# A one-core MLP, local and global attention kernel: a linear product, two reciprocals, one copy and the projection's sine product in new places

## The chip, the cores and the metric

The kernel runs on 1 core of one Trainium2 chip. A core has TensorE (PE, matrix products into PSUM), VectorE (DVE), ScalarE (ACT), GpSimd (POOL) and SyncE (SP, whose queue issues the transfers here); each works through its own list of instructions, and semaphores order them across engines. The metric is the device time of one execution in microseconds (us), lower is better.

## The reference

The reference is a "macaron" block on x of 4 batches, 1024 tokens and 128 features. LN is a layer norm without parameters, all in float32:

```python
x = x + 0.5 * ffn(LN(x))
x = x + attention(LN(x))
x = x + 0.5 * ffn(LN(x))
```

`ffn` has two layers (DEPTH), the same weights in both of its uses. Each layer shifts half of the features by one token, projects to q, k and v (8 heads of 64), normalises q and k and turns them with scaled rotary tables, takes softmax attention over windows of 64 tokens and the window before, projects back and adds; then, shifted again and layer-normed, an MLP of two hidden products of 341 columns, `h = (a + b1) * gelu(g + b1')`, one product back, and adds. `attention` is causal attention over all 1024 tokens with 16 heads of 8, q and k turned by plain rotary tables (`t1*cos - t2*sin`, `t1*sin + t2*cos`).

## The kernel before

**Stages.** The program runs in this order: load and norm, a windowed stage (`ffn`), a norm, the global projection, the global attention, a norm, the windowed stage again, store. All arrays between stages stay in SBUF except q and k of the global attention, which go through DRAM.

**The windowed stage.** `steps` calls `step` once for each of 16 tiles (2 layers of 8 tiles of 128 tokens, all 4 batches), and two times more to drain. In each layer tiles 0, 1 and 7 are unrolled and tiles 2 to 6 are a hardware loop, in which a semaphore's due value is worked out from registers. A step is a software pipeline over three tiles: tile0 (projection, norms, rotation, scores, probabilities), tile1 (one behind: output product `wo`, layer norm) and tile2 (two behind: MLP). It has four slots, s = 0 to 3, one for each batch. The order of the work on each engine is written out by hand as the calls in the four `for s in range(B)` loops of the five engines' programs (PE from line 853, DVE from 1214, ACT from 1511, POOL from 1621; SP's queue in its own `step`).

PE's slot s: `project_qk` (L716) and `project_v` (L706) of batch s, `weigh_values` (L796), `turn_qk` (L743) of the slot before, then by slot `gate` (L809), `linear` (L816), `out_mlp` (L826) or `mean` (L844), then `scores`, `turn_probs` (L780), and at the slot's end `gate(2)`, `linear(2)`, `out_attention` (L836) or `variance` (L851). `scores` of slots 0 and 1 begins with two mask products (L761), the second of which waits for the copy of kT; `scores` of slots 2 and 3 begins with a product of nothing (L755) that waits for the copy of kT as well; the 32 score products are L766. In slot 1 `linear(1)` stands behind the scores. In slot 3 the first half of `turn_probs` stands ahead of them.

DVE's slot s: `sum_exponentials` (L1091) and `reciprocals` (L1100) of the batch two slots back, `squares` (L1113, the sum of squared q and k), `normalise` (L1122), `maxima` (L1150), `rope_cosines` (L1132), `rope_sum` (L1141), and by slot `keep_values` (L1108, slot 1), `gated` (L1159), `layer_out` (L1180, L1186, L1191), `attention_out` (L1202), `scale_centred` (L1212). The reciprocal stands right behind its sum in slots 1 and 2; in slots 0 and 3 `squares` stands between, in slot 3 `attention_out` too.

ACT's slot s: `squares` (L1432), `keep_values` (L1415, slots 0, 2, 3), `keep_outputs` (L1424, the copy into oT), `keep_qk` (L1449 qT, L1453 kT), `inverse_norms` (L1439 logarithm, L1441), `gelu` (L1492) in slot 0, `keep_probs` (L1463), `deviation` (L1506, L1509), `exponentials` (L1475). In slot 1 `keep_qk` stands ahead of `keep_outputs`. POOL scales the probabilities by the reciprocals (L1630), multiplies by the sine table (L1643), and adds for k (L1649).

**PSUM banks.** The four banks of `psr` are given out in turn by the list `JOBS`; a job waits until the job four places before it has been read (`bank_free`). The places that matter here:

```python
JOBS = [("v", 0), ("o2", 0), ("qkt", 0), ("qkt", 1), ("g", 0), ("g", 1), ("pt", 0), ("pt", 1), ("g", 2),
        ("v", 1), ("o2", 1), ("qkt", 2), ("qkt", 3), ("a", 0), ("a", 1), ("pt", 2), ("pt", 3), ("a", 2),
        ("v", 2), ("o2", 2), ("qkt", 4), ("qkt", 5), ("w2", 0), ("pt", 4), ("pt", 5), ("wo", 0), ...
```

`gate(0)`, job ("g", 0), so waits for the copy of ("v", 0); `linear(1)`, job ("a", 1), waits for the copy of ("o2", 1).

**The global projection.** Eight blocks of 512 tokens. For each, PE makes q and k (L918, four matmul records for the two products), the same with swapped rows for the sine part (L922) and v (L926). DVE multiplies by the cosine and sine tables (L1262), POOL adds the two (L1656), and the sum is split into three bfloat16 parts: ACT rounds the first (L1555), DVE subtracts it (L1279), ACT rounds the second (L1550), DVE subtracts it for the third (L1285). DVE copies v (L1269). SP stores each block's parts (L603, L605) and, behind blocks 1, 3 and 7, waits for the stores and loads stacks of heads (L609, L619, L621). There are four buffers of parts; a block's first part waits for the store of the block four before it. Then DVE clears the accumulators in PSUM (L1293) and the global attention's maxima begin.

Of the kernel before, what the change touches and what calls it, by code (L numbers as in the profile page):

```python
# [9 lines left out]
ALU = mybir.AluOpType  # L10
# [54 lines left out]
def program(nc, x, wqkv, qkscale, wo, w1, w2, cols, rope_cos, rope_sin, bandmask, identb_d, identf_d,  # L65
            gw, g_cos, g_sin, causal, stack_ones, out):
    ctx = ExitStack()
    with ctx:
# [65 lines left out]
        def slots(t):  # L134
# [10 lines left out]
                 for t in (qT[:].rearrange("p b j q -> p (b j q)"), oT[:].rearrange("p j b q -> p (j b q)"),  # L145
                           o_all[:, 0:3 * CW], o_all[:, 3 * CW:6 * CW])]
        resid = [t.rearrange("p (a t) -> p a t", a=2) for t in (sqk[:], o_all[:, 6 * CW:8 * CW])]
# [3 lines left out]
        def pT(kt, heads, lo, hi):  # L151
# [106 lines left out]
        grot = sem("grot")  # L258
# [37 lines left out]
            "vector": [v_sb[1], hs_ready, ss_red, qkn_done, t1_done, rot_done, max_done,  # L296
                       esum_done, rsum_done, y1_done, hn_done, glu_done, yo_done],
            "scalar": [rn_log, rn_done, sq_done, qkt_sb, pt_sb, o2_sb, v_sb[0], v_sb[2], v_sb[3], exp_done, seed_done, hq_done, lnv_done, rstd_done,
# [363 lines left out]
        def _(pe):  # L662
# [38 lines left out]
            def step(cur):  # L701
# [151 lines left out]
                for s in range(B):  # L853
                    if tile0 is not None:
                        project_qk(s)
                        project_v(s)
                    weigh_values(s)
                    turn_qk(s)
                    if s == 0:
                        gate(0)  # L860
                        gate(1)
                    if s == 1:
                        linear(0)
                    if s == 2:
                        out_mlp()
                    if s == 3:
                        mean()
                    if s == 3:
                        turn_probs(s, (0,))
                    scores(s)  # L870
                    if s == 1:
                        linear(1)
                    turn_probs(s, (1,) if s == 3 else (0, 1))
                    if s == 0:
                        gate(2)
                    if s == 1:
                        linear(2)
                    if s == 2:
                        out_attention()
                    if s == 3:  # L880
                        variance()
                    turn_result(s)
# [31 lines left out]
            for n in range(2 * B):  # L914
                z = y_in[:, n // 2, 1 + n % 2 * CW:1 + (n % 2 + 1) * CW]
                upto(pe, grot, 2 * n - 1)
# [3 lines left out]
                upto(pe, grot, 2 * n)  # L920
                for j in range(2):
                    last = pe.matmul(ps_s[:, j, :], gw_s[:, 2 + j, :], z, start=True, stop=True)  # L922
# [8 lines left out]
            pe.wait_ge(grot, 4 * B)  # L931
# [102 lines left out]
        def _(dve):  # L1034
# [48 lines left out]
            def step(cur):  # L1083
# [130 lines left out]
                for s in range(B):  # L1214
                    if s == 1:
                        keep_values(s)
                    if s != 2:
                        sum_exponentials(s)
                    if s == 1:
                        reciprocals(s)  # L1220
# [6 lines left out]
                    if s != 1:  # L1227
                        reciprocals(s)
# [29 lines left out]
            def rotated(n, dst, src, tab, part):  # L1258

                dve.wait_ge(gqk_ps, 2 * n + part + 1)  # L1260
                upto(dve, gp1, n - 1)
                dve.tensor_tensor(v3(dst, n % 2), src[:], tab[:, n % 2 * CW:(n % 2 + 1) * CW].unsqueeze(1).broadcast_to([P, 2, CW]),  # L1262
                                  ALU.mult).then_inc(grot, 1)

            def keep_projected_values(n):

                b, u = divmod(n, 2)
                dve.wait_ge(gv_ps, n + 1)
                dve.tensor_scalar(  # L1269
                    v_all[:, b * S:(b + 1) * S].rearrange("p (h t d) -> p t h d", h=GH, t=NT)[:, 4 * u:4 * u + 4, :, :],  # L1270
                    psr[:, u, :].rearrange("p (t h d) -> p t h d", t=4, d=GD), 1.0, None, ALU.mult).then_inc(gv_sb, 1)

            for n in range(2 * B + 1):
                if n < 2 * B:
                    rotated(n, t1, ps_qk, gcos, 0)
                if n > 0:
                    dve.wait_ge(gp1, n)
                    upto(dve, gp2, n - 2)
                    dve.tensor_tensor(resid[(n - 1) % 2], v3(t1, (n - 1) % 2), parts[(n - 1) % 4][:, :, 0, :],  # L1279
                                      ALU.subtract).then_inc(gr1, 1)  # L1280
                if n < 2 * B:
                    rotated(n, t2, ps_s, gsin, 1)
                if n > 0:
                    dve.wait_ge(gp2, n)
                    dve.tensor_tensor(parts[(n - 1) % 4][:, :, 2, :], resid[(n - 1) % 2], parts[(n - 1) % 4][:, :, 1, :],  # L1285
                                      ALU.subtract).then_inc(gp3, 1)
                if n < 2 * B:
                    keep_projected_values(n)
# [3 lines left out]
            dve.wait_ge(grot, 4 * B)  # L1292
# [89 lines left out]
        def _(act):  # L1382
# [24 lines left out]
            def step(cur):  # L1407
# [103 lines left out]
                for s in range(B):  # L1511
                    squares(s)
                    if s == 2:
                        seed_scores(2)
                    if s != 1:
                        keep_values(s)
                        keep_outputs(s)
# [29 lines left out]
            for n in range(2 * B + 1):  # L1547
# [3 lines left out]
                if n < 2 * B:  # L1551
                    act.wait_ge(gsum, n + 1)
# [45 lines left out]
        def _(pool):  # L1598
# [55 lines left out]
            for n in range(2 * B):  # L1654
                pool.wait_ge(grot, 2 * n + 2)
                pool.tensor_tensor(t1[:, n % 2, :], t1[:, n % 2, :], t2[:, n % 2, :], ALU.add).then_inc(gsum, 1)  # L1656
# [91 lines left out]
```

## Time and profile before

| | us |
|---|---|
| median of 3 runs | 2209.67 |
| lowest and highest run | 2209.65, 2211.58 |
| the profiled execution | 2213.67 |
| its span in the trace | 2211.8 |

The profile is of one execution, and every duration quoted comes from it; its own time is 4.0 us over the runs' median, and 1.87 us of it lie outside the span. In the rows further down a timeline line begins with the start (us from the span's start) and the duration; PE is TensorE's products, PEld its weight loads. Records of one line that follow each other are merged ("x8"). Products in the PE are pipelined, so the next record can start before a duration ends.

### The profile page before, as it was taken

How to read it: one execution, taken by the hardware profiler on the slowest of the kernel's cores; microseconds unless marked ns; L12 is line 12 of the kernel's file. 1: busy time of each engine (PE TensorE's matmuls, PEld its weight loads, DVE VectorE, ACT ScalarE, POOL GpSimd, SP SyncE). 2: the span in 40 equal slices, each digit the busy share in tenths (PEclk: the TensorE clock that was granted, in tenths of full speed). 3: DMA queues.
4: the chain of work that ended last, by engine and by line, in shares of the span. 5: the costliest groups of instructions: out<-in, count | busy, mean ns of one | idle time of the engine just before them, and what ended most of it. 6: DMA issues, size and time to landing. Idle time of an engine off the chain costs nothing.

```text
span 2211.8 us, 46094 instructions
## 1 busy us (share of the span) xinstructions
PE 2033.4 (92%) x16760; PEld 1071.1 (48%) x16760; DVE 1624.8 (73%) x1854; ACT 1510.0 (68%) x3226; POOL 905.9 (41%) x864
## 2 busy tenths in 40 slices
PE   7899999999999776999999999878999999999997
PEld 3555555555555332343434334235555555555553
DVE  4888888888888367666676666347888888888884
ACT  4787778778777441665666666657877787787773
POOL 3666656656665131000000000017666666566651
PEclk9999999999999895999999999899999999999998
DMA  4111111111111123011101010011111111111111
GB/s 136 27 25 24 24 24 45 31 35 24 24 24 25 34 79 102 23 35 33 41 27 45 23 44 24 1 36 28 25 24 24 24 46 30 34 24 24 24 25 46
DMA packets 56876, 76.91 MB, mean 35 GB/s; under 512 B 9389, under 2 KB 28673, under 8 KB 56741
## 3 DMA queue, kind: packets, MB, share of 16 engines
q1 hardware_dynamic: 56741, 75.10, 12.8%
q8 instruction: 86, 1.41, 0.3%
q14 instruction: 49, 0.40, 0.1%
HBM read 31.50 MB, written 9.10 MB: 18 GB/s over the span
## 4 chain that ended last, share of the span: by engine, by line
PE 54%; issue 15%; ACT 14%; DVE 10%; POOL 5%; DVEq 0%; DMA 0%; ACTq 0%; POOLq 0%; SPq 0%
PE ps L984 7%; PE psr L947 6%; PE ps L968 6%; ACT pr L1475 6%; PE ps L766 5%; PE psr L809 4%; PE psr L826 4%; PE psr L780 4%; PE ps L716 3%; DVE t L1132 3%; PE psr L816 2%; POOL t L1649 2%; ACT L1533 2%; PE psr L796 2%; POOL pr L1630 2%
## 5 line engine op out<-in xcount | busy, mean ns | idle before, releaser
L1303 DVE TENSOR_REDUCE nm<-psr 128x1 f32<-128x640 f32 (+6 forms) x352 | 353.0, 1027 | 141.4 <-PE psr L948 140.1
L1630 POOL TENSOR_TENSOR pr<-pr,psum_e 128x512 f32<-128x512 f32 x256 | 260.7, 1039 | 317.8 <-DVE psum_e L1100 317.6
L1643 POOL TENSOR_TENSOR t<-qkn,rope_n 128x512 f32<-128x512 f32 x256 | 333.6, 1324 | 84.8 <-DVE qkn L1122 84.5
L1475 ACT ACTIVATE pr<-ps,nmax 128x128 f32<-128x128 f32 x1024 | 277.5, 386 | 18.9 <-DVE nmax L1150 18.3
L1649 POOL TENSOR_TENSOR t<-t 128x512 f32<-128x512 f32 x128 | 204.5, 1597 | 157.4 <-DVE t L1132 155.6
L1463 ACT ACTIVATE prT<-psr 128x512 f32<-128x512 f32 x256 | 143.1, 597 | 182.6 <-PE psr L780 182.6
L1566 ACT ACTIVATE y_in<-ps 128x512 f32<-128x512 f32 x308 | 177.6, 597 | 130.3 <-PE ps L971 109.5
L716 PE MATMUL ps<-wqkv_s,hs 128*128 128x512 f32 x512 | 249.7, 611 | 15.5 <-DVE qkn L1122 6.8
L1566 ACT ACTIVATE t<-ps 128x512 f32<-128x512 f32 (+2 forms) x290 | 144.9, 530 | 114.7 <-PE ps L971 79.5
L1666 POOL COPY gel<-y_att 128x256 f32<-128x256 f32 x16 | 6.3, 400 | 528.3 <-PE ps L984 528.2
L1150 DVE TENSOR_REDUCE nmax<-ps 128x8 f32<-128x1024 f32 x128 | 156.4, 1222 | 87.2 <-PE ps L766 87.2
L1132 DVE TENSOR_TENSOR t<-qkn,rope_n 128x1024 f32<-128x1024 f32 x128 | 217.8, 1701 | 0.1
L1122 DVE SCALAR_TENSOR_TENSOR qkn<-rn,ps 128x1024 f32<-128x1024 f32 x128 | 156.2, 1220 | 70.1 <-ACT rn L1441 70.1
L1091 DVE TENSOR_REDUCE psum_e<-pr 128x8 f32<-128x1024 f32 x128 | 155.3, 1213 | 51.2 <-ACT pr L1475 51.0
L1432 ACT ACTIVATE sqk<-ps 128x1024 f32<-128x1024 f32 x128 | 135.6, 1059 | 59.1 <-PE ps L716 59.1
L780 PE MATMUL psr<-identf,pr 128*128 128x128 f32 x1024 | 150.2, 286 | 21.9 <-POOL pr L1630 21.9
L716 PEld LDWEIGHTS ps<-wqkv_s,hs 128*128 128x128 f32 x512 | 98.7, 196 | 141.5 <-issue 129.7
L1113 DVE TENSOR_REDUCE ss<-sqk 128x16 f32<-128x1024 f32 x128 | 154.0, 1203 | 13.7 <-ACT sqk L1432 12.8
L780 PEld LDWEIGHTS psr<-identf,pr 128*128 128x128 f32 x1024 | 114.6, 144 | 82.3 <-POOL pr L1630 53.5
L796 PEld LDWEIGHTS psr<-prT,vprev 128*64 128x64 f32 x2048 | 104.3, 138 | 99.0 <-issue 99.0
L743 PE MATMUL psr<-identf,t 128*128 128x128 f32 x1024 | 141.9, 280 | 9.0 <-DVE t L1141 4.3
L766 PE MATMUL ps<-kT,qT 64*64 64x128 f32 x4096 | 143.5, 278 | 0.0
(186 smaller groups left out, 4130.2 us busy)
## 6 DMA issues: line engine op xcount, KB each, us to landing
vprev<-vown SPq DMA_DIRECT2D x260, 128.0 KB, 2.2
prT<-scratch_q SPq DMA_DIRECT2D x24, 144.0 KB
pr<-scratch_k SPq DMA_DIRECT2D x24, 144.0 KB
wqkv_s<-wqkv SPq DMA_DIRECT2D x4, 768.0 KB, 4.5
qkn<-scratch_q SPq DMA_DIRECT2D x20, 144.0 KB
vown<-scratch_k SPq DMA_DIRECT2D x20, 144.0 KB
oT<-scratch_q SPq DMA_DIRECT2D x20, 144.0 KB
qT<-scratch_k SPq DMA_DIRECT2D x20, 144.0 KB
```

The source lines that it names most:

```text
L716: last = pe.matmul(ps_qk[:, j, :], hs[:, s, :], wqkv_s[:, j * INNER:(j + 1) * INNER], start=True, stop=True)
L766: last = pe.matmul(ps_s[w * 64:(w + 1) * 64, i, j * P:(j + 1) * P], qT[i * 64:(i + 1) * 64, b, j, w * 64:(w + 1) * 64], kT[i * 64:(i + 1) ...
L780: last = pe.transpose(bank("pt", 2 * s + h)[:, i * P:(i + 1) * P], pr[:, b % 2, 4 * h + i, :], identf[:])
L1122: dve.scalar_tensor_tensor(out=qkn[:, u, :].rearrange("p (h d) -> p h d", d=FD), in0=rn[:].unsqueeze(2).broadcast_to([P, 2 * FH, FD]), sca ...
L1132: dve.tensor_tensor(t1[:, u, :].rearrange("p (a h d) -> p a h d", a=2, d=FD), qkn[:, u, :].rearrange("p (a h d) -> p a h d", a=2, d=FD), r ...
L1150: dve.tensor_reduce(nmax[:, b % 2, :], ps_s[:].rearrange("p a (u k) -> p (a u) k", k=P), axis=AX, op=ALU.max, negate=True).then_inc(max_do ...
L1303: dve.tensor_reduce(nm[:, g % 2, heads[0]:heads[0] + len(heads), t], where[:, :, 0:(t + 1) * P] if 2 <= t < 4 else flat, axis=AX, op=ALU.m ...
L1475: last = act.activation(pr[:, u, j, :], ps_s[:, j // 4, (j % 4) * P:(j % 4 + 1) * P], ACT.Exp, bias=nmax[:, u, j:j + 1])
L1566: act.activation(pT(kt, heads, lo, hi), exp_slot(("exp", g, k))[:, 0:len(heads) * (hi - lo)].rearrange("p (c n) -> p c n", c=len(heads)), ...
L1630: pool.tensor_tensor(half, half, psum_e[:, b % 2, 1, 4 * h:4 * h + 4].unsqueeze(2).broadcast_to([P, 4, P]), ALU.mult).then_inc(p_norm.sem, 1)
L1643: pool.tensor_tensor(dst, src, tab, ALU.mult).then_inc(t2_done.sem, 1)
L1649: pool.tensor_tensor(t1[:, u, INNER:], t1[:, u, INNER:], t2[:, u, INNER:], ALU.add).then_inc(rotk_done.sem, 1)
```

## The change

In the windowed stage `linear(1)` moves to right behind `linear(0)`, ahead of the slot's mask products and scores; slot 3's `turn_probs` moves as a whole behind the scores; DVE's `reciprocals` stands right behind `sum_exponentials` in all slots; and the copy of slot 0's values goes from ACT to DVE, at the start of its slot.

In the projection the sine product is written back into the PSUM bank that holds the swapped product, which alternates between two pairs of banks. DVE adds it to the cosine product (the new `turned_sum`) in place of POOL. The subtraction that gives the third part goes from DVE to POOL, and the copy of v from DVE to ACT. The semaphore `grot` gives way to `gcosd` (cosine product done), `gsind` and `gsum`.

```diff
+        def turned_bank(n):
+            return (ps_s[:], psr[:, 2:4, :])[n % 2]
...
@@ tensor, step
                     if s == 1:
                         linear(0)
+                        linear(1)
...
-                    if s == 3:
-                        turn_probs(s, (0,))
                     scores(s)
-                    if s == 1:
-                        linear(1)
-                    turn_probs(s, (1,) if s == 3 else (0, 1))
+                    turn_probs(s)
@@ tensor, projection
-                upto(pe, grot, 2 * n - 1)
+                upto(pe, gcosd, n)
...
-                upto(pe, grot, 2 * n)
+                upto(pe, gsum, n - 1)
                 for j in range(2):
-                    last = pe.matmul(ps_s[:, j, :], gw_s[:, 2 + j, :], z, start=True, stop=True)
+                    last = pe.matmul(turned_bank(n)[:, j, :], gw_s[:, 2 + j, :], z, start=True, stop=True)
@@ vector, step
-                    if s == 1:
+                    if s < 2:
                         keep_values(s)
                     if s != 2:
                         sum_exponentials(s)
-                    if s == 1:
                         reciprocals(s)
                     if s == 3:
                         attention_out()
...
                     if s == 2:
                         sum_exponentials(s)
-                    if s != 1:
                         reciprocals(s)
@@ vector, projection
+            def times_cosine(n):
+                dve.wait_ge(gqk_ps, 2 * n + 1)
+                upto(dve, gp1, n - 1)
+                upto(dve, gr1, n - 1)
+                dve.tensor_tensor(v3(t1, n % 2), ps_qk[:], table(gcos, n), ALU.mult).then_inc(gcosd, 1)
+            def times_sine(n):
+                dve.wait_ge(gqk_ps, 2 * n + 2)
+                dve.tensor_tensor(turned_bank(n), turned_bank(n), table(gsin, n), ALU.mult).then_inc(gsind, 1)
+            def turned_sum(n):
+                dve.wait_ge(gcosd, n + 1)
+                dve.wait_ge(gsind, n + 1)
+                dve.tensor_tensor(v3(t1, n % 2), turned_bank(n), v3(t1, n % 2), ALU.add).then_inc(gsum, 1)
+            def residual(n):
+                dve.wait_ge(gp1, n + 1)
+                dve.wait_ge(gsum, n + 1)
+                upto(dve, gp3, n - 1)
+                dve.tensor_tensor(resid[n % 2], v3(t1, n % 2), parts[n % 4][:, :, 0, :], ALU.subtract).then_inc(gr1, 1)
             for n in range(2 * B + 1):
                 if n < 2 * B:
-                    rotated(n, t1, ps_qk, gcos, 0)
+                    times_cosine(n)
                 if n > 0:
...
+                    residual(n - 1)
                 if n < 2 * B:
...
+                    times_sine(n)
+                    turned_sum(n)
@@ scalar, step
+                    if s >= 2:
+                        keep_values(s)
                     if s != 1:
-                        keep_values(s)
                         keep_outputs(s)
@@ scalar, projection
                 if n < 2 * B:
+                    b, u = divmod(n, 2)
+                    act.wait_ge(gv_ps, n + 1)
+                    act.activation(v_all[...], psr[:, u, :]..., ACT.Copy).then_inc(gv_sb, 1)
                     act.wait_ge(gsum, n + 1)
@@ gpsimd, projection
-                pool.wait_ge(grot, 2 * n + 2)
-                pool.tensor_tensor(t1[:, n % 2, :], t1[:, n % 2, :], t2[:, n % 2, :], ALU.add).then_inc(gsum, 1)
+                pool.wait_ge(gr1, n + 1)
+                pool.wait_ge(gp2, n + 1)
+                pool.tensor_tensor(parts[n % 4][:, :, 2, :], resid[n % 2], parts[n % 4][:, :, 1, :], ALU.subtract).then_inc(gp3, 1)
```

## Rows read from the trace of the kernel before

**Rows 1.** Part 1 of the page: busy time of each engine.

```profile
PE 2033.4 (92%) x16760; PEld 1071.1 (48%) x16760; DVE 1624.8 (73%) x1854; ACT 1510.0 (68%) x3226; POOL 905.9 (41%) x864
```

**Rows 2.** Windows, two tiles: us; busy PE, PEld, DVE, ACT, POOL (count); PEclk, DMA, GB/s.

```profile
204.59:247.62 43.03, 41.86 (x380) 24.23 (x381) 35.79 (x39) 34.13 (x78) 26.77 (x26) 1.00 0.11 24
333.69:376.47 42.78, 41.82 (x380) 24.16 (x381) 35.70 (x39) 34.13 (x78) 26.79 (x26) 1.00 0.18 47
```

**Rows 3.** Timeline, PE, two tiles: start us, us, line, operation, count, [idle before, releaser].

```profile
204.59 1.95 PE L809 MATMUL psr<-hn,w_s 128*128 128x512 f32 x4 [0.31 <-ACT vown L1415]
...
216.04 0.39 PE L761 MATMUL ps<-mask,identb 128*128 128x512 bf16 x1 [0.39 <-ACT kT L1453]
...
220.42 1.88 PE L716 MATMUL ps<-wqkv_s,hs 128*128 128x512 f32 x4
...
239.49 0.66 PE L780 MATMUL psr<-identf,pr 128*128 128x128 f32 x4 [0.33 <-POOL pr L1630]
...
241.60 1.02 PE L851 MATMUL psr<-hq,ones 128*128 128x512 f32 x2
...
244.18 1.02 PE L706 MATMUL psr<-wqkv_s,hs 128*128 128x512 f32 x2
...
413.25 1.02 PE L851 MATMUL psr<-hq,ones 128*128 128x512 f32 x2
```

**Rows 4.** One line, POOL: count, min/median/max ns, first and last start.

```profile
L1656 POOL TENSOR_TENSOR t<-t x8: 2352/3352/3356, 793.5 to 840.9; 128x1024 f32<-128x1024 f32 x8
```

**Rows 5.** Timeline of the projection, all engines.

```profile
792.89 1.88 PE L918 MATMUL ps<-y_in,wqkv_s 128*128 128x512 f32 x4
...
797.22 1.88 PE L918 MATMUL ps<-y_in,wqkv_s 128*128 128x512 f32 x4
...
802.80 1.06 ACT L1555 ACTIVATE oT<-t 128x1024 bf16<-128x1024 f32 x1 [3.51 <-POOL t L1656]
...
803.89 1.23 DVE L1279 TENSOR_TENSOR y_mid<-t,oT 128x1024 f32<-128x1024 f32 x1 [1.61 <-ACT oT L1555]
...
807.98 1.22 DVE L1262 TENSOR_TENSOR t<-ps,gel 128x1024 f32<-128x1024 f32 x1
...
829.68 0.27 SPq L609 DMA_DIRECT2D vown<-stack_ones  x1
...
849.27 0.91 DVE L1293 MEMSET ps<- 128x1024 f32 x1 [0.34 <-DVE y_mid L1285]
```

**Rows 6.** Timeline, ACT, the same two tiles.

```profile
205.69 0.40 ACT L1439 ACTIVATE lnss<-ss,tiny 128x16 f32<-128x16 f32 x1
...
215.31 0.67 ACT L1453 ACTIVATE kT<-psr 128x512 f32<-128x512 f32 x1
215.79 0.68 ACT L1424 ACTIVATE oT<-psr 128x512 f32<-128x512 f32 x1
...
239.17 0.59 ACT L1453 ACTIVATE kT<-psr 128x512 f32<-128x512 f32 x1
...
410.82 0.59 ACT L1453 ACTIVATE kT<-psr 128x512 f32<-128x512 f32 x1
```

**Rows 7.** Timeline, DVE, the looped tile.

```profile
203.07 1.22 DVE L1091 TENSOR_REDUCE psum_e<-pr 128x8 f32<-128x1024 f32 x1 [0.56 <-ACT pr L1475]
...
214.13 1.22 DVE L1091 TENSOR_REDUCE psum_e<-pr 128x8 f32<-128x1024 f32 x1 [0.84 <-ACT pr L1475]
...
215.59 1.17 DVE L1113 TENSOR_REDUCE ss<-sqk 128x16 f32<-128x1024 f32 x1
...
230.36 1.67 DVE L1132 TENSOR_TENSOR t<-qkn,rope_n 128x1024 f32<-128x1024 f32 x1
...
234.32 1.21 DVE L1091 TENSOR_REDUCE psum_e<-pr 128x8 f32<-128x1024 f32 x1
235.56 1.39 DVE L1202 TENSOR_TENSOR y_att<-psr,y_in 64x512 f32 x2
```

**Rows 8.** Timeline, POOL, the looped tile.

```profile
228.46 2.49 POOL L1643 TENSOR_TENSOR t<-qkn,rope_n 128x512 f32<-128x512 f32 x2
```

## What the change is expected to do to the time

> **What bounds the kernel now.** I read the totals first: TensorE is busy 92% of the span, no other engine over 73% [rows 1]. Then the busy time by stretches: a looped tile of the windowed attention takes 43.03 us, an unrolled one 42.78, with TensorE busy 41.9 and 41.8 of them at the full clock [rows 2]. TensorE's work and a few holes in it make up the tile, and the reader should see which engine ends each hole [rows 3]: 0.31 us ahead of the first gate product (ScalarE's copy of the first slot's values), 0.39 ahead of the second mask product in slot 1 (ScalarE's copy of kT), 0.33 ahead of the turned probabilities in slot 3 (GpSimd's scaling). The three tile edits aim at these holes. The global projection is another regime: its eight blocks follow each other as GpSimd's sums do, 840.9 - 793.5 = 47.4 for seven, 6.8 each [rows 4], while TensorE's block takes 797.22 - 792.89 = 4.33 [rows 5].
>
> **First slot's values to VectorE.** The copy goes in front of VectorE's first exponential sum, which waits 0.56 for ScalarE anyway [rows 7]. The value product of the next tile ends at 244.18 + 1.02 = 245.20 [rows 3]; the sum of that tile is due at 203.07 + 43.03 = 246.10. The copy has 512 columns, at most 0.7 by the 1.2 of 1024 [rows 5], so it fits with 0.2 to spare and costs nothing; without that cover it would cost the part that sticks out. The first hole closes. But the loop over the tile gains nothing: ScalarE has no idle time between its exponentials and its slot-1 copies, and the relief is lost at once. Its logarithm at 205.69 [rows 6] needs the squares' sum, and a reciprocal between a sum and the squares' sum makes the step from start to start 215.59 - 214.13 = 1.46 [rows 7]: in slot 0 that sum now ends at 203.07 + 1.46 + 1.17 = 205.70, just when ScalarE used to begin.
>
> **Second linear product ahead of mask and scores.** Its PSUM bank (place 14 of JOBS, bank 2) was last used by o2 of slot 1 (place 10), which ScalarE releases with the oT copy, at 215.79 + 0.68 = 216.47, after kT at 215.98 [rows 6]. Before, that was hidden behind mask and scores. Now TensorE waits for it, until 216.53 with the 0.06 that kT's release took (the mask product began at 216.04), 0.49 later than the old wait and with the same work behind it. A small stall of the third linear product (0.1 to 0.2 between these rows' steps) goes. So slot 2's projection starts some 0.4 after 220.42 [rows 3]. What hides this: in slot 2 VectorE's cosine product starts at 230.36 and ends at 232.03, 1.08 after GpSimd's products end (228.46 + 2.49 = 230.95) [rows 7, 8]. It waits for GpSimd, whose time is set by the chain of VectorE and ScalarE, so scores that come 0.4 later move nothing behind it. If that cover is gone, 0.4 per tile is lost.
>
> **Slot 3: both halves of the probabilities behind the scores, the reciprocal ahead.** The reciprocal now precedes the output sum and the squares' sum: a step of 1.46 instead of 235.56 - 234.32 = 1.24, so 0.22 more [rows 7]. GpSimd's scaling comes over 2 us earlier and nobody waits for it. What is late next is kT: ScalarE ends it at 239.17 + 0.59 = 239.76 [rows 6], now 239.98, and TensorE can begin the scores at 240.04 where it began the turns at 239.49 [rows 3]. Turns and scores took 241.60 - 239.49 = 2.11, and take that in the new order too, so the variance product starts at 242.15, 0.55 after 241.60. Deviation, exponentials and the next tile's projection follow it. In an unrolled tile the same sum is 410.82 + 0.59 + 0.22 + 0.06 + 2.11 = 413.80 against 413.25 [rows 3, 6]; slot 2 may come a little later there, as its work has fewer stalls to swallow: I take 0.6. In slot 0 the earlier reciprocal frees nothing that is waited for; in slots 1 and 2 nothing is moved.
>
> Thirty tiles have this slot 3 with work all around it: 15 in each of the two stages, 10 of them looped. Sum: 20 x 0.55 + 10 x 0.6 = **+17.0 us**. Bounds: 0.35 each (a reciprocal that costs no more than 0.02) is +10.5; with slot 1's 0.4 uncovered in the 28 tiles that have linear products, +28.
>
> **The projection.** Removed: GpSimd's sum (shortest 2.35, median 3.35 [rows 4]) between two VectorE products. Added: VectorE's sum of PSUM and SBUF. Moved: the values' copy to ScalarE, the third part's subtraction to GpSimd. A block's chain is now: from a sum's end ScalarE's first part, 1.06 and its release, 1.10 (VectorE's next cosine product runs beside it), then residual, sine product and sum at 1.22 to 1.23 each, as the PSUM product and the SBUF difference [rows 5]: 4.8. No row has a VectorE product that writes PSUM; the clearing of PSUM takes 0.91 for the same 1024 columns, the nearest product 1.22 [rows 5]: I take 1.22. TensorE's 4.33, ScalarE's two parts and copy (2 x 1.06 + about 0.65) and GpSimd's 2.35 lie beside it. The first sum ends 1.22 after 793.5, at 794.7; seven blocks on it is 828.3; then first part 1.06, residual 1.22, second part 1.06, GpSimd 2.35 and 0.4 of releases: 834.4 for the clearing that stood at 849.27 [rows 5]. **-14.9 us**. On SP's queue the second block's stores and all behind them move some 2 us ahead; the last first part reuses a buffer whose store was on its way until 829.68 [rows 5], so about 827.5, just before it is due at 828.3. A miss costs 1 to 2.
>
> The Trainium skill's page "VectorE: DVE Perf Modes", in its section on the TRN2 errata, charges an operation that reads PSUM 62 cycles (an estimate of 0.065 us) more than one on SBUF alone. By it the eight sums would cost 0.5 us more than above. The trace disagrees: 1.22 with PSUM, 1.23 without [rows 5].
>
> **Sum.** The profiled execution took 2213.67, 1.87 of it outside its span; +17.0 - 14.9 = +2.1 makes it 2215.8. The runs' median is 2209.67, 4.0 lower, so I forecast 2211.8. About 0.2% (4.4 us) is what a measurement can tell from no change.
>
> **Rivals.**
> - Slower, by GpSimd's subtraction in the projection. It starts 1.15 after a residual's end (the second part, and a release), and the next residual is due at 3.5. At 2.35 it is just done. At 3.35 it ends at 4.5, and VectorE's residual, which reads two SBUF tensors as the cosine product does that waited for GpSimd [rows 7, 8], starts 1.0 later in six blocks: +6, 2217.8. It decides from 2.35 on. For it: the median of the eight GpSimd sums [rows 4]. Against: the next residual comes after GpSimd, so nothing of that kind runs beside it. The Trainium skill's page "SBUF — State Buffer", section "Who interferes with whom", has the rule: of such a pair, the later waits for the whole of the earlier. By that rule, the trace agrees.
> - Slower, by slot 1: the 0.4 is not absorbed in slot 2: 28 x 0.4 = 11, 2223. For: TensorE is the busiest engine [rows 1]. Against: the cosine product ends with GpSimd.
> - Faster: the closed hole of slot 0 counts in full, 28 x 0.31 = 8.7: 2203.1. For: TensorE has that hole in every tile [rows 3]. Against: ScalarE's full row of work behind it.
> - That the second product fills no hole is in the forecast itself: there the change does not do what its place suggests.
>
> **Chances.** Forecast 0.51, GpSimd 0.18, slot 1 0.13, slot 0's hole 0.18. The forecast's own range is 2205 to 2217, of which 0.40 lies within 0.2%, 0.06 under and 0.05 over. So faster 0.24, same 0.40, slower 0.36. Range 2201 to 2221: it holds the forecast, the GpSimd rival with a miss of the stores, the hole of slot 0 with half of the lower bound, and the nearer part of slot 1's.
>
> **What would show it.** In the tile: no hole ahead of the first gate product; over 1 us ahead of the second linear product, ended by ScalarE's oT; in slot 3 a hole of 0.6 to 1.1 ended by kT; periods of 43.6 (looped) and 43.4. In the projection: 4.8 from one residual to the next, and the clearing some 15 us earlier against the projection's start. The forecast is wrong if the tile's period stays at 43.0, if blocks are over 5.2 apart, or if VectorE's residual is seen to wait for GpSimd.

## The result, and the profile after

The changed kernel's median is 2216.14 us in 19 runs, the kernel's before 2211.58 in 19 runs beside it: a ratio of 1.0025, 95% interval 1.0016 to 1.0034, which is 3.5 to 7.5 us slower. That is just over the 0.2% that the prediction took as the least a measurement can tell from no change, and the interval begins below it. The sum in the prediction was +2.1. The profiled execution took 2221.6, its span 2219.7.

Part 1 of the page of the changed kernel (answers to [rows 1]):

```profile
PE 2021.3 (91%) x16760; PEld 1072.2 (48%) x16760; DVE 1604.9 (72%) x1878; ACT 1492.4 (67%) x3202; POOL 926.3 (42%) x864
```

Windows of two tiles, a looped and an unrolled one, from first gate product to first gate product (answers to [rows 2]):

```profile
209.18:252.63 43.45, 41.26 (x382) 24.16 (x381) 35.29 (x40) 33.42 (x77) 27.83 (x26) 1.00 0.11 24
339.52:382.97 43.45, 41.17 (x383) 24.17 (x382) 35.13 (x40) 33.44 (x77) 27.72 (x26) 1.00 0.17 46
```

By the profile TensorE is busy 0.6 us less in each tile than in [rows 2], and the tile is longer: 43.45 for 43.03 and 43.45 for 42.78. Its time went into two waits. TensorE's timeline in the looped tile (answers to [rows 3]; lines of the changed kernel are numbered 2 to 12 higher):

```profile
209.18 1.88 PE L814 MATMUL psr<-hn,w_s 128*128 128x512 f32 x4
...
221.39 1.12 PE L821 MATMUL psr<-hn,w_s 128*128 128x512 f32 x2 [1.34 <-ACT oT L1430]
...
225.70 1.88 PE L721 MATMUL ps<-wqkv_s,hs 128*128 128x512 f32 x4
...
230.38 2.74 PE L831 MATMUL psr<-act_t,w_s 128*128 128x512 f32 x6
232.97 0.17 PE L760 MATMUL ps<-nothing,identb 128*128 128x2 bf16 x1
233.06 1.10 PE L771 MATMUL ps<-kT,qT 64*64 64x128 f32 x32
234.10 1.09 PE L785 MATMUL psr<-identf,pr 128*128 128x128 f32 x8
235.03 3.60 PE L841 MATMUL psr<-oT,wo_s 128*128 128x512 f32 x8
238.46 1.88 PE L721 MATMUL ps<-wqkv_s,hs 128*128 128x512 f32 x4
...
245.02 0.18 PE L760 MATMUL ps<-nothing,identb 128*128 128x2 bf16 x1 [0.85 <-ACT kT L1459]
...
247.09 1.02 PE L856 MATMUL psr<-hq,ones 128*128 128x512 f32 x2
```

The hole ahead of the first gate product (L814) is gone. The second linear product (L821) waits 1.34 for ScalarE's oT, and in slot 3 the product of nothing (L760) waits 0.85 for kT. The waits of TensorE over the whole span say the same of all tiles (engine, line, waited for: us in total, times, longest), here after and then before:

```profile
PE psr L821 <- ACT oT L1430: 42.2, 30, 2.6
PE ps L760 <- ACT kT L1459: 40.8, 36, 2.4
```

```profile
PE psr L780 <- POOL pr L1630: 21.9, 34, 1.6
PE ps L761 <- ACT kT L1453: 14.2, 34, 0.6
PE psr L809 <- ACT vown L1415: 8.3, 27, 0.3
```

What was 44 us of waits at three places is 83 at two. All five places together, with the smaller waits that each of them has in the other kernel, go from 55 to 87.

The projection of the changed kernel, all engines (answers to [rows 5]):

```profile
797.10 1.96 PE L920 MATMUL ps<-y_in,wqkv_s 128*128 128x512 f32 x4 [2.69 <-DVE y_in L1070]
...
807.01 2.14 POOL L1668 TENSOR_TENSOR qT<-sqk,qT 128x1024 bf16<-128x1024 f32 x1 [60.87 <-ACT qT L1557]
807.03 1.23 DVE L1278 TENSOR_TENSOR t<-psr,t 128x1024 f32<-128x1024 f32 x1
...
811.85 1.22 DVE L1278 TENSOR_TENSOR t<-ps,t 128x1024 f32<-128x1024 f32 x1
...
825.49 0.56 SPq L608 DMA_DIRECT2D scratch_q<-y_mid  x1
...
834.10 1.06 ACT L1566 ACTIVATE y_mid<-t 128x1024 bf16<-128x1024 f32 x1 [2.65 <-DMA scratch_k<-y_mid]
...
844.93 0.91 DVE L1299 MEMSET ps<- 128x1024 f32 x1 [3.69 <-POOL y_mid L1668]
```

The sums of VectorE (L1278) follow each other every 4.82, GpSimd's subtraction (L1668) takes 2.14 and nothing of VectorE waits for it between blocks. Two waits are left in this stretch: ScalarE's first part of the seventh block waits, idle for 2.65 where the other blocks have 0.93, for a store, and the clearing (L1299) waits 3.69 for GpSimd's last third part. From the first product to the clearing it takes 844.93 - 797.10 = 47.83; before, it took 849.27 - 786.80 = 62.47 [rows 5].

The span, cut at the first projection of each windowed stage, its first and last W2 product (`out_mlp`; up to the first one the pipeline fills), the projection's first product, the clearing and the start of the second norm:

| us | before | after |
|---|---|---|
| load and norm | 34.74 | 37.06 |
| first windowed stage: fill, then tiles to the last W2 | 104.48 + 622.89 | 106.39 + 628.97 |
| drain and norm | 24.69 | 24.68 |
| projection to the clearing | 62.47 | 47.83 |
| global attention | 604.58 | 604.75 |
| norm | 20.52 | 22.92 |
| second windowed stage: fill, then tiles | 102.12 + 625.79 | 105.39 + 632.24 |
| drain, store | 9.52 | 9.47 |

The tiles give 6.08 + 6.45 = +12.5, the projection gives back 14.6. The load and the norm, +4.7 together, come at two lengths in the profiles below too. The load, ahead of all changed code, takes 34.6 to 35.3 or 36.9 to 37.7, without a pattern. The norm takes 20.5 or 22.4 to 23.0; where it is long the granted clock is 0.87 to 0.88 in it, where it is short 0.98 to 0.99. It is short in all six kernels with the old projection and long in five of the eight with the new one, so some of its 2.4 may come with the change; no run settles that.

### The profile page after: what moved, and what is told of

It is laid out like the page before. It is cut to its first block, busy times and chain, and to the rows that moved or that the text cites. A ratio compares the mean times of both kernels' runs of the same rounds, so it can differ in the third digit from the quotient of the medians.

```text
span 2219.7 us, 46106 instructions
## 1 busy us (share of the span) xinstructions
PE 2021.3 (91%) x16760; PEld 1072.2 (48%) x16760; DVE 1604.9 (72%) x1878; ACT 1492.4 (67%) x3202; POOL 926.3 (42%) x864
## 4 chain that ended last, share of the span: by engine, by line
PE 51%; ACT 19%; DVE 16%; issue 10%; POOL 2%; DMA 1%; SPq 1%; DVEq 0%; ACTq 0%; POOLq 0%
PE ps L986 7%; PE psr L949 6%; PE ps L970 6%; ACT pr L1481 5%; PE ps L771 4%; PE psr L831 4%; PE psr L785 3%; DVE ss L1115 3%; DVE psum_e L1093 3%; PE ps L721 3%; PE psr L821 3%; ACT gel L1498 2%; DVE t L1134 2%; ACT L1540 2%; PE psr L801 2%
## 5 line engine op out<-in xcount | busy, mean ns | idle before, releaser
L1654 POOL TENSOR_TENSOR t<-qkn,rope_n 128x512 f32<-128x512 f32 x256 | 360.4, 1429 | 196.1 <-DVE qkn L1124 196.1
L1134 DVE TENSOR_TENSOR t<-qkn,rope_n 128x1024 f32<-128x1024 f32 x128 | 186.5, 1457 | 0.1
L821 PE MATMUL psr<-hn,w_s 128*128 128x512 f32 (+1 forms) x192 | 103.5, 623 | 42.2 <-ACT oT L1430 42.2
```

The costliest lines, as they stand in the source:

```text
L1134: dve.tensor_tensor(t1[:, u, :].rearrange("p (a h d) -> p a h d", a=2, d=FD), qkn[:, u, :].rearrange("p (a h d) -> p a h d", a=2, d=FD), r ...
L1654: pool.tensor_tensor(dst, src, tab, ALU.mult).then_inc(t2_done.sem, 1)
```

## The experiments

Twelve kernels ran, each beside the kernel before on the same chip. The tile is read in each from the same five marks of TensorE: first gate product, projections of slots 1, 2 and 3, variance product. This table, of one looped tile of the first stage (that of [rows 2] in the kernel before), is what the readings rest on; the last column is an unrolled tile, the second of the first stage's three in a row.

| us | gate to slot 1 | to slot 2 | to slot 3 | to variance | to next gate | looped tile | unrolled |
|---|---|---|---|---|---|---|---|
| before | 5.13 | 10.70 | 13.03 | 8.15 | 6.02 | 43.03 | 42.80 |
| linear_only | 5.14 | 11.11 | 12.76 | 8.13 | 6.02 | 43.16 | 43.17 |
| turns_only | 5.14 | 10.69 | 13.04 | 8.46 | 6.02 | 43.35 | 43.17 |
| values_only | 5.06 | 10.75 | 13.03 | 8.16 | 5.54 | 42.54 | 42.24 |
| values_recip3 | 5.07 | 10.77 | 13.04 | 8.26 | 5.54 | 42.68 | 42.48 |
| values_recip | 5.18 | 10.94 | 13.04 | 8.26 | 5.54 | 42.96 | 42.69 |
| after_no_recip | 5.07 | 11.16 | 12.76 | 8.40 | 5.54 | 42.93 | 43.00 |
| after_no_linear | 5.18 | 10.94 | 13.04 | 8.70 | 5.54 | 43.40 | 43.10 |
| after | 5.17 | 11.35 | 12.76 | 8.63 | 5.54 | 43.45 | 43.45 |

In the second layer the looped tiles are longer in every kernel, 43.64 before and 44.06 after, by the same +0.42. All 28 periods from first gate product to first gate product (14 in each stage) add up, against the kernel before, to +5.6 in linear_only, +8.7 in turns_only, -11.7 in values_only, -0.8 in values_recip, 0.0 in after_no_recip, +9.6 in after_no_linear and +13.4 in after. So the changed kernel's tiles lose nothing without the reciprocals of slots 0 and 3, and 13.4 with them.

### The projection alone (proj_only)

The windowed stage's loops as before; the projection's part of the diff whole.

> The kernel before with the projection's part of the change alone. Forecast's theory: parts add up, so the projection alone gives what the changed kernel's trace shows from the projection's first product to the clearing of the accumulators, 47.83 us where it was 62.47: -14.6 us, ratio 0.9934, with the tile periods of before (43.04 looped, 42.7 to 42.8 unrolled). Rival: the earlier clearing is taken back in the global attention (the loads of the first heads' stacks or the stores would end last there), and less than half is left, -7 or less, ratio 0.9968 or more.

Measured: 2200.43, ratio 0.995 (0.9932 to 0.9967). From first product to clearing 47.51, tiles 43.04 as before. So the projection's part keeps its gain through the global attention (604.65 behind the clearing, 604.58 before). The median gives some 10.5 less, between the forecast's 14.6 and the rival's 7. Its size in the traces must be read at one clock. In the five other kernels with the old projection the same stretch takes 62.47 (linear_only, turns_only, values_recip) or 60.75 (values_only, values_recip3). The first 3 us of the projection, in windows of before and of values_only:

```profile
786.80:789.80 3.00, 3.00 (x5) 1.38 (x6) 0.14 (x1) 0.00 (x0) 0.00 (x0) 0.67 0.00 0
```

```profile
781.26:784.26 3.00, 3.00 (x7) 1.40 (x8) 0.94 (x1) 0.00 (x0) 0.00 (x0) 1.00 0.00 0
```

The 0.67 is a mix of the two levels, 1.2 and 2.4 GHz; ahead of it TensorE had done the same in both, the norm's products and 2.69 of waiting for the norm. With it the projection's first products take longer (2.76 for the first four in before, 1.96 in values_only), and the stretch is 1.72 longer. The profile of before has the low clock there, those of the changed kernel and proj_only have the full one; after_no_linear has the new projection at the low clock and takes 49.63. At equal clock the change is 47.83 - 60.75 = **-12.9** (49.63 - 62.47 = -12.8).

### The second linear product alone (linear_only)

```diff
                         linear(0)
+                        linear(1)
...
                     scores(s)
-                    if s == 1:
-                        linear(1)
```

> The kernel before with the second linear product alone moved ahead of the mask products and scores of slot 1. Forecast's theory: TensorE waits over 1 us for ScalarE's copy of the weighed values, slot 2 starts some 0.4 later, and that is swallowed in slot 2, as VectorE's cosine product there waits for GpSimd: looped period 43.04, ratio 1.000. Rival: slot 2 does not swallow it, 0.4 in each of 28 tiles: +11, ratio 1.005, looped period 43.4.

Measured: 2214.34, ratio 1.0018 (1.0007 to 1.0029). Between the two: the stall moves slot 2 by 11.11 - 10.70 = 0.41, as forecast, and slot 2 swallows 13.03 - 12.76 = 0.27 of it in a looped tile. In an unrolled one it swallows 0.20 of 0.68, and slot 3 another 0.12. TensorE's timeline of it:

```profile
216.07 1.12 PE L816 MATMUL psr<-hn,w_s 128*128 128x512 f32 x2 [1.10 <-ACT oT L1423]
...
220.38 1.88 PE L716 MATMUL ps<-wqkv_s,hs 128*128 128x512 f32 x4
...
233.14 1.88 PE L716 MATMUL ps<-wqkv_s,hs 128*128 128x512 f32 x4
```

### Slot 3's turned probabilities alone (turns_only)

```diff
-                    if s == 3:
-                        turn_probs(s, (0,))
                     scores(s)
-                    turn_probs(s, (1,) if s == 3 else (0, 1))
+                    turn_probs(s)
```

> The kernel before with slot 3's turned probabilities moved whole behind the scores, the reciprocals where they were. Forecast's theory: the scores begin 0.06 behind the copy of kT, turns and scores take the same 2.11, so the variance product comes 0.33 later and the tile with it: looped period 43.37, 30 x 0.33 = +10, ratio 1.0045, a hole of about 0.65 ahead of the product of nothing in slot 3. Rival: the stall is swallowed before the next tile's slot 3, as the values' hole ahead of the first gate product shrinks by as much: period within 0.1 of 43.04, ratio 1.000 to 1.001.

Measured: 2222.93, ratio 1.0049 (1.0031 to 1.0066). The forecast's theory holds to 0.02: slot 3 is 0.31 longer and the looped period 43.35, with this wait in TensorE's timeline:

```profile
244.11 0.18 PE L755 MATMUL ps<-nothing,identb 128*128 128x2 bf16 x1 [0.68 <-ACT kT L1451]
```

### The first slot's values alone, and with the reciprocals (values_only, values_recip, values_recip3)

```diff
@@ vector, step
-                    if s == 1:
+                    if s < 2:
                         keep_values(s)
@@ scalar, step
+                    if s >= 2:
+                        keep_values(s)
                     if s != 1:
-                        keep_values(s)
                         keep_outputs(s)
```

> The kernel before with slot 0's copy of the values on VectorE alone, ahead of its exponential sum. Forecast's theory: the hole ahead of the first gate product closes, but ScalarE's logarithm still waits for the sum of squares, and the tile's period stays at 43.04: ratio 1.000. Rival: the closed hole counts in full, 0.31 in each of 28 tiles: -8.7, ratio 0.996, looped period 42.73.

Measured: 2199.89, ratio 0.9955 (0.9937 to 0.9972), looped period 42.54. The rival, and more than its 0.31: the variance-to-gate stretch is 0.48 shorter, and nothing of it is lost behind.

values_recip adds the reciprocals in slots 0 and 3 right behind their sums, values_recip3 in slot 3 alone (its first test is `s in (1, 3)`, its second `s in (0, 2)`):

```diff
                     if s != 2:
                         sum_exponentials(s)
-                    if s == 1:
                         reciprocals(s)
...
                     if s == 2:
                         sum_exponentials(s)
-                    if s != 1:
                         reciprocals(s)
```

> The kernel before with two parts: slot 0's copy of the values on VectorE, and every reciprocal right behind its sum. Alone the copy took 0.49 from each tile (42.55 looped). Theory now: in slot 0 the reciprocal puts VectorE's sum of squares, and so ScalarE's logarithm, some 0.3 later, now that ScalarE waits for it: looped period 42.8 to 42.9, ratio 0.997 to 0.998. Rival, the forecast's own step: the reciprocal takes back all of the relief, period 43.0 to 43.1, ratio 1.000. Second rival: a reciprocal of 0.2 hides beside other work, period 42.55, ratio 0.9955.

> The kernel before with slot 0's copy of the values on VectorE, and the reciprocal ahead of the sum of squares in slot 3 alone. With the reciprocals of both slots early the looped period was 42.97, with neither 42.55. Theory, from the timelines of these two: slot 3 costs 0.1 (kT 0.24 later, of which the scores feel 0.07), slot 0 the other 0.3: looped period 42.65. Rival, the forecast's own price: 0.22 in slot 3, period 42.77.

Measured: values_recip 2211.05, ratio 0.9997 (0.9988 to 1.0007), period 42.96, so nearer its rival than its theory; values_recip3 2205.32, ratio 0.9984 (0.9974 to 0.9993), period 42.68, as its theory had it. The reciprocals cost 0.42 of the 0.49 that the copy gave: 0.10 in slot 3 and 0.31 in slots 0 and 1, the latter through ScalarE. Its timeline, values_only and then values_recip:

```profile
199.72 0.63 ACT L1509 ACTIVATE rstd<-hq 128x512 f32<-128x512 f32 x1
...
204.11 0.68 ACT L1453 ACTIVATE kT<-psr 128x512 f32<-128x512 f32 x1
204.83 0.31 ACT L1439 ACTIVATE lnss<-ss,tiny 128x16 f32<-128x16 f32 x1
...
210.81 2.17 ACT L1475 ACTIVATE pr<-ps,nmax 128x128 f32<-128x128 f32 x8
```

```profile
201.61 0.63 ACT L1507 ACTIVATE rstd<-hq 128x512 f32<-128x512 f32 x1
...
206.00 0.68 ACT L1451 ACTIVATE kT<-psr 128x512 f32<-128x512 f32 x1
207.01 0.31 ACT L1437 ACTIVATE lnss<-ss,tiny 128x16 f32<-128x16 f32 x1 [0.33 <-DVE ss L1113]
...
212.99 2.18 ACT L1473 ACTIVATE pr<-ps,nmax 128x128 f32<-128x128 f32 x8
```

Without the reciprocal the logarithm follows kT at once; with it ScalarE is idle for 0.33 until VectorE's sum of squares. From the deviation's end part (L1509, L1507) to the exponentials of slot 0 it is 11.09 and 11.38.

### The change without one of its parts (after_no_recip, after_no_linear)

The first undoes the last diff above in the changed kernel, the second this one:

```diff
                         linear(0)
-                        linear(1)
...
                     scores(s)
+                    if s == 1:
+                        linear(1)
```

> The changed kernel with the reciprocals of slots 0 and 3 back behind the sum of squares, all else of the change kept. Theory now: the copy (-0.49), the turns (+0.32) and the linear product (+0.13) of the single runs add up and the reciprocals are the remaining 0.47 of the changed kernel's +0.43: looped period 42.9 to 43.1, ratio to the kernel before 0.993 to 0.995 by the projection. Rival: the remainder comes from the linear product, which stalls longer (1.34 instead of 1.10) when the copy is on VectorE: looped period 43.2 or more, ratio 0.997 or more.

> The changed kernel with the second linear product back behind the scores of slot 1, all else of the change kept. Forecast's theory: the linear product's stall is swallowed in slot 2, so the looped period stays at 43.45. Theory now: alone it cost 0.13 in looped and 0.38 in unrolled tiles, and it does the same here: looped 43.3, unrolled 43.05 to 43.1, and 2 x (10 x 0.13 + 4 x 0.38) = 5.6 us less than the changed kernel, ratio 1.000 to the kernel before. Rival: with the copy on VectorE the stall is 1.34 instead of 1.10 long and counts for more, looped 43.1 or less, ratio 0.998.

Measured: after_no_recip 2204.91, ratio 0.9971 (0.996 to 0.9981), looped period 42.93; after_no_linear 2213.25, ratio 1.0018 (1.0008 to 1.0027), looped 43.40, unrolled 43.10. The looped period of after_no_recip is as expected, its ratio is not. That of after_no_linear was expected at 43.3, and the product counts for less there than alone. The reciprocals are 43.45 - 42.93 = 0.52 of the changed kernel's tile, 0.10 and 0.19 in slots 0 and 1, 0.23 in slot 3, where the scores now wait for kT with nothing ahead of them. The linear product costs the change 0.05 in looped and 0.35 in unrolled tiles. After_no_recip took some 6 us more than its periods and the projection give (20 x -0.1, 10 x 0.2, -12.9: ratio 0.994). About 3 of it is the fill of the second stage, 105.3 where before had 102.1; the rest is open.

### A faster kernel (proj_values, proj_values_early, proj_values_clear, proj_values_split)

proj_values keeps the two parts that were faster alone. The other three move two waits that the projection still has:

```diff
-            dve.wait_ge(gp3, 2 * B)
             dve.memset(acc[:], 0.0).then_inc(zero_done, 1)
...
             def finish(g, half):
+                if g == 0 and half == 0:
+                    dve.wait_ge(gp3, 2 * B)
```

and, in SyncE's queue, early (below) stores blocks 2 and 3 ahead of the first heads' loads, split has two of the four heads' loads between these stores and two behind, clear leaves the queue as it was:

```diff
                 store_parts(n)
-                if n in (1, 3):
-                    for k in (n - 1, n):
-                        sp.wait_ge(gparts_out[k], 64)
-                    load_ones(n // 2)
-                    load_stacks(n // 2)
+                if n == 3:
+                    for d in range(2):
+                        for k in (2 * d, 2 * d + 1):
+                            sp.wait_ge(gparts_out[k], 64)
+                        load_ones(d)
+                        load_stacks(d)
```

> The kernel before with the two parts that were faster alone, the projection and slot 0's copy of the values on VectorE. They lie in different stages, so theory: they add up, 0.995 x 0.9955 = 0.9905, looped period 42.55, clearing some 48 us behind the projection's first product. Rival: the two do not add, as something else sets the end of a stage (a load, the clock): ratio over 0.993.

> As the projection-and-values kernel, and two waits that the changed projection still has are moved: VectorE's wait for the last third part stands ahead of its first write to those buffers, in the global attention, in place of ahead of the clearing (3.69 idle there in the changed kernel); and SyncE stores blocks 2 and 3 before it loads the first heads' stacks (1.7 of ScalarE's first part in block 7). Theory: both are on the path, 3.7 + 1.7 = 5.4 less than the kernel without them, ratio to before 0.988, clearing some 42.5 behind the projection's first product. Rival: the maxima that follow wait for the loads of the heads' stacks, or the loads of the third group come late, and under 2 us is left: ratio 0.990.

> As the projection-and-values kernel with VectorE's wait for the last third part alone moved out of the way of the clearing; SyncE's queue as in the changed kernel, so ScalarE's first part of block 7 waits for a store again (1.7 to 2.0). Theory: the clearing comes 3.5 earlier, some 44 behind the projection's first product, and the stacks are there in time, so the stretch behind it keeps 604.7: ratio 0.990. Rival: VectorE's clearing was not on the path, as TensorE's products or the loads end last: the stretch behind the clearing grows by as much, ratio 0.9917.

> As the projection-and-values kernel with VectorE's wait for the last third part moved out of the way of the clearing, and SyncE's queue in another order than in the early kernel: store of block 2, two of the first four heads' stacks, store of block 3, the other two stacks, then the next four heads. In the early kernel TensorE's first maxima waited 7.40 for the loads, until 827.73, and 2 us of the clearing's gain were given back. Theory: with the first stacks issued some 2 us earlier the loads no longer end last, ScalarE's first part of block 7 doesn't wait either, and the stretch from clearing to the second norm is back at 604.5 to 605 with the clearing 42.5 to 43 behind the projection's first product: 2 us less than the early kernel, ratio 0.9875. Rival: the transfers take their time whatever the order; the store of block 3 or the stacks are late again, ratio 0.9885 or more.

| | median | ratio (interval) | first product to clearing | clearing to second norm |
|---|---|---|---|---|
| proj_values | 2192.54 | 0.9917 (0.9903 to 0.9931) | 48.18 | 604.70 |
| early | 2185.33 | 0.9885 (0.987 to 0.99) | 42.64 | 606.78 |
| clear | 2187.59 | 0.9898 (0.9879 to 0.9918) | 45.65, low clock | 604.39 |
| split | 2189.49 | 0.9913 (0.9899 to 0.9927) | 44.33, low clock | 604.98 |

The two parts add up: looped period 42.55, 48.18 to the clearing, and an interval that holds the product of the two alone, 0.9905. The low clock costs 1.7 in this stretch: ScalarE's first part of the first block starts 6.30 behind the first product at the full clock, 8.00 at the low one. Less that, clear reaches the clearing after 43.95 and split after 42.6. So both waits were on the path. The 48.18 - 43.95 = 4.23 of clear are 0.75 of a shorter wait for the store (2.25 idle, 3.00 in proj_values) and 3.48 of the wait for GpSimd (0.21 idle ahead of the clearing, 3.69 in proj_values); in early and split ScalarE waits for no store. Early gave 2.1 back: TensorE's first maxima waited for the loads until 1 us behind the clearing; in split that wait ends ahead of the clearing (823.24). Rows of TensorE (early, split) and of ScalarE and VectorE (clear):

```profile
827.73 0.27 PE L953 MATMUL psr<-pr,prT 72*128 72x128 bf16 x1 [7.40 <-DMA pr<-scratch_k]
```

```profile
822.83 0.27 PE L958 MATMUL psr<-pr,prT 72*128 72x128 bf16 x1 [6.02 <-DMA pr<-scratch_k]
```

```profile
819.25 1.06 ACT L1572 ACTIVATE y_mid<-t 128x1024 bf16<-128x1024 f32 x1 [2.25 <-DMA scratch_k<-y_mid]
...
826.59 0.91 DVE L1303 MEMSET ps<- 128x1024 f32 x1 [0.21 <-issue]
```

By the two stretches split (42.6 + 605.0) is ahead of clear (648.3) and early (649.4); by the medians it is last, and its expected 0.9875 was missed. In the profiles its second windowed stage, which the moved waits do not touch, takes 8.9 more from first projection to last W2 product than clear's, its first stage 2.6 less. The intervals overlap, so which of the three is best stays open; all three beat both kernels, by over 1% the changed one.

## Why the prediction was near in its sum and wrong in two of its steps

- **Slot 3: +0.55.** Right. 8.63 - 8.15 = +0.48 in the changed kernel, ended by kT as said. The turns' 0.33 was 0.31 alone and 0.24 beside the other edits (8.40 for 8.16), the reciprocal's 0.22 was 0.23.
- **Slot 0: "the loop over the tile gains nothing".** Wrong in one of its two reasons. The step "ScalarE has no idle time ... the relief is lost at once" overlooked that taking a copy off ScalarE shortens that row itself, by the 0.47 from its start to the next copy's, in ScalarE's timeline of before:

```profile
203.79 0.65 ACT L1415 ACTIVATE vown<-psr 128x512 f32<-128x512 f32 x1
204.26 0.66 ACT L1424 ACTIVATE oT<-psr 128x512 f32<-128x512 f32 x1
```

What loses it is the second reason, the reciprocal ahead of the squares' sum, an edit of its own, and it takes 0.31 of the 0.49 in slots 0 and 1. Together they gain 0.19, where the prediction said nothing, in the three stretches up to slot 2 (values_recip: 5.54 + 5.18 + 10.94 = 21.66 for 21.85).
- **Slot 1: 0.4, "absorbed in slot 2".** The 0.4 was right, 0.41. That it is hidden was wrong: it looked at what VectorE waits for in slot 2, but slot 3's projection is started by TensorE's own row (W2 product, scores, turns, output product, from 230.38 to 238.46 one behind the other in the timeline above), and only the small stalls that this row had, 0.27, swallow anything. Most of them is one: from the turned q and k to the W2 product it took 1.13 before and takes 0.93 now. TensorE's rows of before, then of after:

```profile
224.17 1.09 PE L743 MATMUL psr<-identf,t 128*128 128x128 f32 x8
225.30 2.82 PE L826 MATMUL psr<-act_t,w_s 128*128 128x512 f32 x6
```

```profile
229.45 1.09 PE L748 MATMUL psr<-identf,t 128*128 128x128 f32 x8
230.38 2.74 PE L831 MATMUL psr<-act_t,w_s 128*128 128x512 f32 x6
```

What was left over is 0.13 alone, 0.05 in a looped tile of the change and 0.35 in an unrolled one.
- **The tile term, +17.0.** The two errors have opposite signs, and that they nearly cancel is luck. In the looped tile slots 0 to 2 give -0.48 + 0.04 + 0.65 - 0.27 = -0.06, where the prediction said nothing, so that +0.42 was measured where 0.55 was said. The unrolled +0.65 where 0.6 was said is no better: slot 3 gives 0.47 of it, slots 0 to 2 the rest. The tiles and the drains show +12.5, the two fills +1.9 and +3.3 more. How much of the second fill's is the change stays open: it is 105.2 to 105.9 in all four kernels with the turns moved, with 0.83 to 0.84 of the clock granted between 30 and 40 us behind its first projection; without the move it is 101.5 to 102.5 in eight kernels, with 0.99 to 1.00 of the clock there, but over 106 in two, with 0.83 to 0.84.
- **The projection, -14.9.** The block of 4.8 was right (4.82), so was the 1.22 for a product that writes PSUM (1.23). The term was mis-sized by the "miss" that it left out: a first part did wait for its store, 1.72 longer than in other blocks. It was not the last block's but the seventh's, whose store (the third block's, 825.49) stands in SyncE's queue behind all loads of the first heads. -14.9 + 1.7 = -13.2; at equal clock it measured -12.9, and the last 0.3 is not accounted for.
- **GpSimd's subtraction** did not decide: it ends at 807.01 + 2.14 = 809.15, VectorE's residual follows at 809.38, and it never took the 3.35 of the old sum [rows 4]. The Trainium skill's page "SBUF — State Buffer", section "Who interferes with whom", lets a GpSimd operation and one of VectorE with two SBUF inputs exclude each other for their whole length; here the two never meet, so this stretch does not test it. The rival of slot 0 was right for the part alone (-11.7 where it said -8.7), that of slot 1 for half of its price alone (+5.6 of 11) and a third in the change (13.4 - 9.6 = 3.8).
- **The sum.** Terms as measured at equal clock: +12.5 from tiles, some of the fills' 5.2, -12.9: -0.4 to +4.8, where +2.1 was said and 3.5 to 7.5 were measured. So most of the fills' time, or some of the norm's, must belong to the change; which of them is open. That the forecast came near is in part luck: the tile term was 3.6 to 4.5 too high, the projection's 2.0 too favourable, and the fills were not in it.

## What to carry to other kernels

Price each edit of a bundle alone and the pairs too: here one edit that gains 0.49 a tile stands beside one that takes 0.42 back, as the engine relieved by the first is made to wait by the second. A stall on an engine whose row behind it is dense is not hidden by what other engines wait for: follow that engine's own row to the next slot. When an operation moves to another engine, look at the waits that were free on the old one, as the wait of the clearing for the third part was: moving that wait gave 3.5.

## What was not expected of the hardware

- The projection's first 3 us run at 0.64 to 0.69 of the clock in seven of the fourteen profiles and at 1.00 in the other seven, with the old projection and with the new, which moves the stretch by 1.7. In three of the seven (turns_only, values_recip, after_no_linear) the drain and norm ahead of it are 1.7 shorter, so that the two together are as long as at the full clock. Each kernel has one profile here, so whether one kernel shows both is open, and two profiles must be compared stretch by stretch.
- VectorE's product from PSUM back into the same PSUM banks takes as long as a difference of two SBUF tensors, where the Trainium skill's page "VectorE: DVE Perf Modes", section on the TRN2 errata, charges a read of PSUM more: the measurement decides. One line each, in the changed kernel (count: shortest/median/longest ns):

```profile
L1272 DVE TENSOR_TENSOR ps<-ps,act_t x4: 1223/1225/1232, 800.8 to 829.8; 128x1024 f32<-128x1024 f32 x4
```

```profile
L1285 DVE TENSOR_TENSOR sqk<-t,y_mid x2: 1224/1225/1226, 814.2 to 835.2; 128x1024 f32<-128x1024 f32 x2
```

- The loads of four heads' stacks let TensorE begin 7.1 to 7.4 us behind the end of the last of their issues (815.71 to 822.83 in split, 820.29 to 827.73 in early), so their place in SyncE's queue counts in these two kernels, where the loads end last.
- In slot 0 of the changed kernel GpSimd's two sine products take 3.48, where the other slots have 2.48 to 2.61, and VectorE's rope sum waits 1.16 for them. By the times VectorE's cosine product, which starts 0.88 into the pair, has slipped in between the two; no run tests this. Rows of GpSimd and VectorE:

```profile
212.97 3.48 POOL L1654 TENSOR_TENSOR t<-qkn,rope_n 128x512 f32<-128x512 f32 x2 [1.16 <-DVE qkn L1124]
```

```profile
213.85 1.47 DVE L1134 TENSOR_TENSOR t<-qkn,rope_n 128x1024 f32<-128x1024 f32 x1
216.48 0.69 DVE L1143 TENSOR_TENSOR t<-t 128x512 f32<-128x512 f32 x1 [1.16 <-POOL t L1654]
```
